# A decoder layer on one core: the second pair's transfers of k issued by ScalarE, and a closing's seven steps placed further apart

**Trace summary.** How to read it: one execution, slowest core, us unless ns; L and a number is a source line. 1 busy time by engine, 2 the same in 40 slices (tenths; PEclk the granted TensorE clock), 3 DMA queues, 4 the chain that set the end, 5 groups by cost and what they waited for, 6 DMA issues and landing times.

```text
span 413.0 us, 8823 instructions
## 1 busy us (share of the span) xinstructions
PE 375.9 (91%) x3368; PEld 312.4 (76%) x3368; DVE 267.1 (65%) x673; ACT 182.6 (44%) x364; POOL 140.9 (34%) x256
## 2 busy tenths in 40 slices
PE   8889999979599999998798878879999999999993
PEld 8779859746475677666676557869989989989991
DVE  3769955887467878677868536545646746665650
ACT  3221352236365647665645664233425334533430
POOL 4474503224233647335446554501110111011101
PEclk9999999999899999999989999988999999999999
DMA  7994057266410660057001017179988989887000
GB/s 237 297 250 122 0 157 201 77 233 185 125 52 2 167 197 29 27 145 218 29 27 51 31 39 249 45 240 409 332 291 283 312 251 314 285 310 233 26 11 6
DMA packets 61022, 67.10 MB, mean 162 GB/s; under 512 B 13236, under 2 KB 55798, under 8 KB 60980
## 3 DMA queue, kind: packets, MB, share of 16 engines
q1 hardware_dynamic: 58564, 62.36, 48.2%
q0 software_dynamic: 1728, 3.85, 2.7%
q10 hardware_dynamic: 688, 0.33, 0.3%
HBM read 43.04 MB, written 9.51 MB: 127 GB/s over the span
## 4 chain that ended last, share of the span: by engine, by line
PE 74%; DVE 12%; issue 4%; SPq 3%; DMA 3%; ACT 2%; POOL 1%; POOLq 0%; DVEq 0%; ACTq 0%
PE bank L1586 17%; PE bank L1604 7%; PE bank L1310 6%; PE bank L1396 4%; PE bank L1619 3%; PE bank L1608 3%; PE bank L1240 3%; PE bank L1230 3%; DVE mx L957 3%; PE bank L1454 2%; PE bank L1274 2%; PE bank L1375 2%; PE bank L1316 2%; PE bank L1254 2%; PE bank L1334 2%
## 5 line engine op out<-in xcount | busy, mean ns | idle before, releaser
L719 ACT ACTIVATE pT<-bank 128x512 f32<-128x512 f32 x96 | 55.1, 597 | 20.1 <-PE bank L1371 9.8
L545 POOL TENSOR_SCALAR_AFFINE_SELECT pT<-pT 128x256 f32<-128x256 f32 (+1 forms) x96 | 45.9, 487 | 48.0 <-ACT pT L719 47.1
L625 POOL DMA_INDIRECT out_dram<-region_q x20 | 19.4, 970 | 122.1 <-DVE region_q L1133 114.3
L808 ACT ACTIVATE hT_high<-bank 128x384 fp32r<-128x384 f32 (+1 forms) x48 | 21.8, 454 | 75.8 <-PE bank L1586 75.8
L1155 DVE SCALAR_TENSOR_TENSOR hT_low<-bank,hT_high 128x384 fp32r<-128x384 f32 (+1 forms) x48 | 24.6, 513 | 33.6 <-ACT hT_high L808 33.6
L957 DVE TENSOR_REDUCE mx<-bank 128x2 f32<-128x512 f32 x64 | 42.5, 682 | 2.3 <-PE bank L1341 2.1
L1586 PE MATMUL bank<-xdT,region_k 128*128 128x160 f32 x256 | 36.1, 299 | 0.0
L1586 PEld LDWEIGHTS bank<-xdT,region_k 128*128 128x128 f32 x256 | 35.1, 190 | 0.0
L1604 PE MATMUL bank<-w_high,hT_high 128*128 128x256 f32 x128 | 34.1, 293 | 0.0
L1604 PE MATMUL bank<-w_low,hT_high 128*128 128x256 f32 x128 | 32.7, 283 | 0.0
L651 ACT ACTIVATE oT<-bank 128x256 f32<-128x256 f32 (+1 forms) x42 | 17.4, 415 | 28.8 <-PE bank L1396 23.4
(11 more groups left out here) (216 smaller groups left out, 933.6 us busy)
## 6 DMA issues: line engine op xcount, KB each, us to landing
region_k<-in_L_ffn_w_dram SPq DMA_DIRECT2D x14, 1024.0 KB, 7.3
region_w<-in_L_ffn_w_dram SPq DMA_DIRECT2D x7, 1024.0 KB, 6.5
region_v<-in_L_ffn_w_dram SPq DMA_DIRECT2D x7, 1024.0 KB, 6.3
region_q<-parts SPq DMA_DIRECT2D x48, 128.0 KB
region_k<-parts SPq DMA_DIRECT2D x48, 128.0 KB
region_q<-in_L_ffn_w_dram SPq DMA_DIRECT2D x4, 1024.0 KB, 7.9
region_q<-slots SPq DMA_DIRECT2D x21, 130.0 KB, 4.2
slots<-blank SPq DMA_DIRECT2D x1, 2600.0 KB, 13.6
```

The source lines that it names most:

```text
L545: pool.affine_select(out=view, in_=view, compare_op=ALU.is_ge, fill=0.0, base=0, pattern=[[0, heads], [1, P]], channel_multiplier=-1).then ...
L719: act.activation(pT[:, n % 6, :], bank[2 + n % 2], ACT.Exp, scale=1.0 / D ** 0.5).then_inc(exp_ok, 1)
```

**Timings so far.**

| what | value |
| --- | --- |
| time, median of 3 | 413.44 us (412.78 to 414.41) |
| the profiled execution's own time, and its span | 414.74 us, 413.0 us |
| PE, PEld busy | 375.9 us (91%), 312.4 us (76%) |
| DVE, ACT, POOL busy | 267.1 us (65%), 182.6 us (44%), 140.9 us (34%) |
| mean granted clock of TensorE | 0.982 of full speed |
| chain that ended last | PE 74%, DVE 12%, issue 4%, SPq 3%, DMA 3%, ACT 2% |

**Task.**

```python
def attention(query, key, value, wq, bq, wk, bk, wv, bv, wo, bo):
    q, k, v = (query @ wq + bq), (key @ wk + bk), (value @ wv + bv)   # (8, 256, 256), 16 heads of 16
    scores = einsum('bqhd,bkhd->bhqk', q, k) - causal
    attn = softmax(scores / sqrt(256))
    return einsum('bhqk,bkhd->bqhd', attn, v) @ wo + bo

def experts(tokens, gate_w, w1, w2):
    probs = softmax(tokens @ gate_w.T)                 # 16 experts
    mask = one_hot(argmax(probs)) * (place in the expert < CAP)
    h = relu(dispatched @ w1)                          # (16, CAP, 1024)
    return combine * (h @ w2)

x = x + retention(layernorm(x))
x = x + attention(layernorm(x), ctx, ctx, ...)
x = x + experts(layernorm(x), gate_w, w1, w2)
```

**Change tried.** For the second pair (p = 1), SyncE no longer issues the twelve transfers of k; ScalarE does, the three of the high part behind `middle` of the same half and the three of the other parts at the step at which SyncE had them. The closing's steps of TensorE, VectorE, ScalarE and GpSimd move: the second half of the transposes from 5 to 6, and the steps 1 to 4 by one step each (ScalarE's last one stays at 14); step 5 stays at 15 on PE and DVE. For the last two sequences (b >= B - 2), which TensorE, VectorE and ScalarE had treated like the others, the tables `PE_LAST`, `DVE_LAST` and `ACT_LAST` hold the old places, but with step 5 at 14 and ScalarE's step 4 at 13.

```diff
@@ SyncE, stack_parts
                 if n == 0 and p >= 1:
                     zero_rows(p)
+                if p == 1 and which == 1:
+                    return
                 sp.wait_ge(pj_act, 10 * p + 5 + n)
@@ ScalarE
+            def stack_k(n, high):
+
+                g = n % 2
+                if high:
+                    act.wait_ge(pj_act, 10 + 5 + n)
+                else:
+                    act.wait_ge(split_ok, 2 * G + n + 1)
+                for c, combo in enumerate(COMBOS):
+                    if (combo[1] == 0) == high:
+                        act.dma_start(kst[c:KS:len(COMBOS), 1, g * HG:(g + 1) * HG, :], parts[:, 1, g, combo[1], :]
+                                      ).then_inc(stack_in[1], 16)
+
@@ ScalarE, the loop over T
                 if split_at(T, MIDDLES):
                     middle(*split_at(T, MIDDLES))
-                for b, v in visits_at(T, ACT_VISITS):
+                if split_at(T, MIDDLES) in ((1, 2), (1, 3)):
+                    stack_k(split_at(T, MIDDLES)[1], True)
+                if split_at(T, STACKS) in ((1, 2), (1, 3)):
+                    stack_k(split_at(T, STACKS)[1], False)
+                for b, v in visits_at(T, ACT_VISITS, ACT_LAST):
@@ VectorE, TensorE, the loop over T
-                for b, v in visits_at(T, DVE_VISITS):
+                for b, v in visits_at(T, DVE_VISITS, DVE_LAST):
...
-                for b, v in visits_at(T, PE_VISITS):
+                for b, v in visits_at(T, PE_VISITS, PE_LAST):
@@ the tables
-PE_VISITS = {0: 4, SECOND: 5, 1: 6, 2: 8, 3: 10, 4: 12, 5: 15}
-DVE_VISITS = {0: 4, SECOND: 5, 2: 8, 4: 12, 5: 15}
-ACT_VISITS = {1: 6, 3: 10, 4: 14}
-POOL_VISITS = {NORM: 9, 5: 17}
+PE_VISITS = {0: 4, SECOND: 6, 1: 7, 2: 9, 3: 11, 4: 13, 5: 15}
+DVE_VISITS = {0: 4, SECOND: 6, 2: 9, 4: 13, 5: 15}
+ACT_VISITS = {1: 7, 3: 11, 4: 14}
+POOL_VISITS = {NORM: 10, 5: 17}
 POOL_LAST = {NORM: 12, 5: 16}
+PE_LAST = {0: 4, SECOND: 5, 1: 6, 2: 8, 3: 10, 4: 12, 5: 14}
+DVE_LAST = {0: 4, SECOND: 5, 2: 8, 4: 12, 5: 14}
+ACT_LAST = {1: 6, 3: 10, 4: 13}
```

**After the run.** New time over old: 1.0254, so slower.

| what | value |
| --- | --- |
| time after, median of 6 | 421.74 us (419.40 to 424.25) |
| time before in the same series, median of 6 | 413.11 us (409.27 to 415.03) |
| ratio after to before | 1.0254, 95% interval 1.021 to 1.0299 |
| the profiled execution's own time, and its span | 423.20 us, 421.2 us |

The ratios here and in the experiments, with their 95% intervals, come from the fast executions alone, while the medians beside them are of all, so a ratio can differ from the quotient of the two medians, by up to 0.6%.

The account below looks back on a forecast made before the run. In the attention cycles TensorE was taken as busy most of the time, stopping only at a few waits. 413.4 - 1.0 (second pair's start) - 2.7 (spread closing) = 409.7 us, between 406.5 and 413.2.

Parts of the forecast that it names:

- a gain of 2.7 us from placing the closing's steps further apart: Closing's second half in the attention cycles: spreading fills TensorE's waits, 2.3 + 1.1 = 3.4 us, less some 0.7 us.
- 0.7 us for steps that come closer to the last one: Closing: waits that the later fifth and sixth steps, now closer to the seventh, bring back, some 0.7 us.
- 2.3 us back from two waits of 1.16 us for o_n: Closing's second half, cycles that project nothing: a step between the halves fills TensorE's two waits, 2.3 us in all.
- another 1.1 us from the clock: After the first wait for o_n: granted clock 0.57 over 2.6 us, worth about 1.1 us of full speed, regained.
- the second pair's scores 1 us earlier: Start of the second pair: with ScalarE issuing k's transfers, scores come about 1 us earlier instead of 3.5 us.
- TensorE held back by 2 to 3 us: Before the second pair: exponentials queued behind ScalarE's transfers, and the wait for VectorE's split, delay TensorE 2 to 3 us.
- 7.6 us of issuing against 5.3 us of idle ScalarE: ScalarE's in-order stream before the second pair: transfers occupy 4 x 1.9 = 7.6 us; 5.3 of 12.70 us were free.
- The strongest way to the other side: Stalled ScalarE starts the second pair 3 us later, spreading gives back only 1 us: 415.5 us; chance of slower 0.10.

**Why the prediction was wrong.**

The forecast was 409.7 us, 3.7 us faster; the kernel takes 421.74 us, 2.5% more. The main cause of the loss is a step that the prediction never looked at: the new tables move the output projection's products (eight products with wo, 1.9 us) from the last step of a cycle into the first step of the next. At the old place they stood between TensorE's last scores of a cycle and the transposes of the maxima, which wait for VectorE's last maximum, and every second cycle also ahead of the first scores of a new pair, which wait for the stacked transfers. They covered the first wait in part or whole, and shortened the second. With the new tables alone the kernel took 419.48 us against 412.55 us (ratio 1.0215); with the same tables but the projection and its residual put back one step it took 410.20 us (ratio 0.9963), and with only TensorE's products put back 410.35 us (ratio 0.9989). With nothing changed but the order of the two within the step, transposes first and products behind, the kernel took 415.82 us against 411.81 us (ratio 1.0153, interval 1.0064 to 1.0242).

Point by point:

- The prediction expected a gain of 2.7 us from placing the closing's steps further apart. Alone, that cost 2.15% (1.27 to 3.03%). It named the price of moving the steps as 0.7 us for steps that come closer to the last one. The price was elsewhere: the waits before the transposes went from 1.8 to 6.6 us in six cycles, the waits for the stack of the third and fourth pair from 0.97 us each to 2.07 and 1.32 us, and behind the latter the products with wo ran 2.98 and 3.62 us instead of 1.98, at a granted clock that had fallen. Together 4.8 + 1.5 + 2.6 = 8.9 us, by one pair of profiles; between the medians, the new tables alone cost 6.9 us. Of the price that it did name little shows: the waits of the next cycle's first half for the counts went from 2.8 to 3.3 us.
- It expected 2.3 us back from two waits of 1.16 us for o_n, the divided heads, before the second half of the closing's first transposes. These waits did vanish. But step 1, the transposes of o_n, kept its distance of one step from the second half, while it lost the filler in between, the products of the sums over the values (0.86 us), which now run a step ahead of the second half: its own wait for o_n rose from 0.6 to 2.7 us. Together the two were 2.9 us before and 2.7 us after. The expected gain was moved, not won.
- It expected another 1.1 us from the clock, which was 0.57 for 2.6 us behind the first of these two waits. In the changed kernel the clock at the counterpart of that place, 216.5 to 222.7 us, is 1.00, but before it, behind the fourth pair's wait of 1.32 us for the stack, it is 0.59 for 4.2 us, which is 1.7 us of full speed.
- It expected the second pair's scores 1 us earlier through ScalarE's transfers, with TensorE held back by 2 to 3 us meanwhile. They came 4.2 us later in the changed kernel (114.41 instead of 110.23) and 2.5 us later with the transfers alone (112.77). That TensorE would be held back was right, and the size was not. With the transfers alone on ScalarE the kernel took 413.28 us against 412.55 us, ratio 1.0053 (1.0018 to 1.0088). ScalarE's stream is in order, so three transfers (1.9 to 2.3 us) and the wait for VectorE's split stood ahead of an exponential: ScalarE was idle 3.56 us before it, of which 2.1 us was issuing, and TensorE waited 4.12 us. After that wait the granted clock of TensorE was 0.61 over 4 us. In the changed kernel the same cycle ends 7.8 us later, of which about 1.6 us are the four products with wk that ran at the lower clock before ScalarE's first transfer (3.58 instead of 1.96 us), and the next one wins back 5.8 us, of which 3.49 us are the wait for the stack, which TensorE no longer meets because it comes later.
- The error in this step was to compare sums: 7.6 us of issuing against 5.3 us of idle ScalarE. The issuing came in blocks of 1.9 us at places where TensorE was waiting for exactly the next exponential, so much of a block went through to TensorE, and the clock's cost came on top: with the transfers alone, the next eight products with wv took 3.42 us where the eight behind them took 1.99.
- The strongest way to the other side that it named, 415.5 us (its terms, 413.4 + 3 - 1, give 415.4), rested on ScalarE's stall and a smaller gain from the spreading. The stall was the smaller part, 0.5% of 2.5%, and that the spreading could lose by itself was in no branch. The two parts measured singly, 0.5% and 2.2% (0.7 and 6.9 us between the medians), add up to the whole within their intervals.

On the issue of transfers, the Trainium skill's page "DMA: Bandwidth & Descriptors", section "Issuing engines are not separate DMA queues", says that transfers started by several engines share the same DMA engines and that starting them from more than one saves only the sequencers' time. The traces agree as to the time of issuing: with both issuing, the last transfer of the second pair's stack was issued by 105.7 us instead of 108.4, and 7.9 us of issuing went from SyncE to ScalarE. The page calls that time usually small beside the transfer; here it was 1.9 us for three transfers of 128 KB, of which the last had landed 2.4 us after its start, and it now stood in a stream that TensorE waits for.

On the clock: behind an idle time of 3.91 us in the changed kernel the granted clock was 0.50 over 4.4 us, the lower of the two levels, 1.2 GHz. The Trainium skill's page "TensorE: Matmul & The Clock Gate", section "Part 1: The HAM clock gate (the "warmup" mystery)", names 1.2 and 2.4 GHz as the only two states; the eight products with wv, 3.73 us there against 1.89 us in the next group, agree.

**What to carry to other kernels.**

Work that stands in front of a wait is cover for it, and has a value that its own duration does not show: before moving a step, look what the engine waits for right behind its old place, with the step taken out of the sum. A gap opened in front of one step often only passes the wait to the next, if their distance stays the same. Transfers issued from an engine whose stream others wait for cost their issue time in blocks, and blocks do not fit into idle time that lies in small pieces.

**What the runs showed that was not expected.**

- The spreading itself, without the move of the projection, was no loss: 410.20 us, ratio 0.9963 (0.9931 to 0.9995), and with TensorE's products alone put back 410.35 us, ratio 0.9989 (0.9945 to 1.0033). That the first lies near the 2.7 us that were forecast is luck as far as the traces tell: the wait for o_n was moved there too (2.7 us before the transposes of o_n), and what went in its place was the rest of the wait before the transposes of the maxima, 1.8 us. That wait was zero in all six later cycles, 0.90 us less in two of them than before.
- The profile of the changed kernel was 11.4 us behind that of before at the last closing's output projection (265.7 against 254.3 us) and only 8.2 us at the end. In the profile of before, the granted clock was 0.58 from 274 to 280 us and 0.86 from 280 to 286 us, behind a wait of 2.11 us; in that of after it was 1.00 at the same part of the experts. That is 6 x 0.42 + 6 x 0.14 = 3.4 us. The change does not explain it: from the last closing's output projection to the end the profile of before took 158.7 us and the other six 154.5 to 155.5, the kernel with only the order swapped among them. So a single pair of profiles can understate a loss by what the clock does elsewhere.
